# A two-tile closing stage, another order of the low parts of W, fewer dummy matmuls and later filler blocks in a fused attention and mixture-of-experts layer

**Profile.** One profiled execution on the slowest core, in us unless ns is written; L12 is line 12 of the kernel. 1 busy time (PEld: TensorE's weight loads), 2 busy tenths in 40 slices (PEclk: granted clock), 3 DMA queues, 4 the chain that ended last, 5 costly groups with the idle time before them and its releaser, 6 DMA issues. The chain is left out here.

```text
span 217.7 us, 4008 instructions
## 1 busy us (share of the span) xinstructions
PE 184.8 (85%) x1203; PEld 137.1 (63%) x1203; DVE 150.6 (69%) x452; ACT 97.0 (45%) x287; POOL 136.3 (63%) x125
## 2 busy tenths in 40 slices
PE   7999989369989989999899999998998399999000
PEld 7988879369755556555556565654564189999000
DVE  6867777999416467486657656958376875994994
ACT  2387588283534565355554435463537322222000
POOL 3369679864476778887768786788647740009900
PEclk9999999997999999999999999999999769999855
DMA  4999999996167899999998999899998459999255
GB/s 138 362 354 397 397 418 417 378 297 140 27 189 197 209 267 240 257 222 247 279 279 236 208 309 246 216 231 265 247 224 192 67 93 274 376 391 385 85 193 194
DMA packets 36733, 55.20 MB, mean 254 GB/s; under 512 B 5796, under 2 KB 28006, under 8 KB 36712
## 3 DMA queue, kind: packets, MB, share of 16 engines
q1 hardware_dynamic: 27328, 42.87, 59.1%
q0 software_dynamic: 6144, 9.44, 23.5%
q10 hardware_dynamic: 3240, 2.63, 3.7%
HBM read 37.36 MB, written 17.56 MB: 252 GB/s over the span
## 5 line engine op out<-in xcount | busy, mean ns | idle before, releaser
L586 POOL DMA_INDIRECT expert_sums<-eo,to_row x32 | 53.3, 1665 | 21.9 <-ACT eo L714 15.3
L954 PE MATMUL ps<-gu,gxT 128*64 128x192 f32 x256 | 27.9, 338 | 1.4 <-ACT gxT L692 1.1
L565 POOL DMA_INDIRECT gx<-token_rows,from_row x16 | 16.1, 1009 | 10.3 <-DVEq L1097 5.8
L769 PE MATMUL ps<-wT_hi,xT_lo 128*128 128x256 f32 (+1 forms) x64 | 22.2, 347 | 0.0
L769 PE MATMUL ps<-wT_hi,xT_hi 128*128 128x256 f32 (+1 forms) x64 | 22.1, 346 | 0.0
L769 PE MATMUL ps<-wT_lo,xT_hi 128*128 128x256 f32 (+1 forms) x64 | 22.1, 345 | 0.0
L987 PE MATMUL ps<-dn,hidT 96*64 96x256 f32 x128 | 21.3, 412 | 0.0
L954 PEld LDWEIGHTS ps<-gu,gxT 128*64 128x64 f32 x256 | 15.7, 136 | 7.9 <-issue 4.4
L714 ACT ACTIVATE eo<-ps 128x256 f32<-128x256 f32 x32 | 12.2, 382 | 18.0 <-PE ps L987 18.0
L769 PE MATMUL ps<-bias_hl,ones 128*128 128x256 f32 (+1 forms) x32 | 13.6, 424 | 6.9 <-ACT q L604 5.3
L610 ACT ACTIVATE v<-ps 128x256 f32<-128x256 f32 x16 | 6.1, 384 | 24.8 <-PE ps L769 24.8
(11 more groups left out here) (183 smaller groups left out, 518.4 us busy)
## 6 DMA issues: line engine op xcount, KB each, us to landing
gu<-_L_ffn_gate_up_proj_dram SPq DMA_DIRECT2D x64, 192.0 KB, 4.3
expert_sums<-zeros SPq DMA_DIRECT2D x10, 640.0 KB, 8.3
dn<-in_L_ffn_down_proj_dram SPq DMA_DIRECT2D x32, 192.0 KB, 4.3
x<-in_L_attn_X_dram SPq DMA_DIRECT2D x4, 512.0 KB, 6.0
token_rows<-q SPq DMA_DIRECT2D x4, 512.0 KB, 7.0
expert_sums<-q SPq DMA_DIRECT2D x4, 512.0 KB, 7.6
wT_hi<-expert_sums SPq DMA_DIRECT2D x8, 256.0 KB, 6.6
wT_lo<-expert_sums SPq DMA_DIRECT2D x8, 256.0 KB, 7.9
```

The source lines that it names most:

```text
L565: pool.indirect_dma_start(gx_row[i % GX], None, rows[:, :], bass.IndirectOffsetOnAxis(ap=from_row[:, i:i + 1], axis=0)).then_inc(gx_in[i % ...
L586: pool.indirect_dma_start(sums[:, :], bass.IndirectOffsetOnAxis(ap=to_row[:, i:i + 1], axis=0), eo[:, i % 4, :], None, compute_op=ALU.add) ...
L769: mm = pe.matmul(o, a, b, start=(m == 0), stop=(m == len(mms) - 1))
L954: mm = pe.matmul(ps[CAP * e:CAP * e + CAP, B_H, 0:2 * I], gxT[:, i % 2, kd, CAP * e:CAP * e + CAP], gu[:, i % NW, e, kd, :], start=(kd == ...
```

**Old kernel.**

| what | us |
|---|---|
| time, median of three runs | 220.37 |
| profiled execution, its own time | 219.48 |
| its span in the profile | 217.7 |
| PE busy in 40 to 50 us / 50 to 60 us | 4.74 / 9.91 |
| PE busy in 65 to 100 us / 100 to 150 us / 150 to 165 us | 34.02 / 47.90 / 14.82 |
| PE busy in 165 to 170 us / 170 to 175 us | 3.41 / 1.97 |
| granted clock in 170 to 175 us / 175 to 180 us / 180 to 200 us | 0.65 / 0.67 / 1.00 |
| PE in the closing stage, one tile (0.59 + 0.22 + 0.71 in the chain of waits) | 1.52 |
| busy share of the DMA engines in 180 to 200 us | 0.99 to 1.06 |
| last DVE add ends | 214.8 |

**Reference program.**

```python
xn = layernorm(x)
Q, K, V = split(xn @ W_in.T + b_in);  Q, K = rope(Q, 128), rope(K, 128)
A = sum over the 1024 tokens of (K / |K|) * V           # one row of 256 per sequence
attn = (A * Q) @ W_out.T + b_out + xn
scores = softmax(xn @ gate_w.T);  the 6 best of 64 experts per token
# an expert takes at most 64 tokens, two experts make a pair of 128 rows
routed = sum over chosen experts of score * (silu(xn @ Wg) * (xn @ Wu)) @ Wd      # 256 -> 96 -> 256
shared = (silu(xn @ Sg.T) * (xn @ Su.T)) @ Sd.T                                   # 256 -> 192 -> 256
out = x + attn + routed + shared
```

**Patch.** The closing stage works in eight steps of two tiles: one transposing group of four, one ACT copy of 512 columns, one low part of 512, and two output tiles in one PSUM bank. The DVE adds two table parts a step: table 0, and then the first four parts of table 1. The POOL no longer adds to x; it adds table 2 into table 1 for parts 4 to 7. The token sums and the scaled W_out of the second sequence (`token_sums(1)`, `scale_wout(1)`) move from pair 31 behind the first two dense tiles. On the POOL the low parts of W stand ahead of the score sums. Ten of the dummy matmuls (`keep_warm`) go. The lists that place K, V, up blocks and their followers run to later pairs.

```diff
-KEEP_WARM = {"gate": 5, "x": (0, 2, 2, 2), "logits": (2, 2, 1, 1)}
+KEEP_WARM = {"gate": 5, "x": (0, 0, 0, 0), "logits": (2, 0, 0, 0)}
-LATER = 4
+STEPS = NT // PART
+LATER = 2
+POOLED = 4
-KV_AT = (0, 1, 3, 5, 7, 8, 11, 13, 14, 17, 19, 20, 23, 25, 26)
-UP_AT = (2, 6, 9, 12, 15, 18, 21, 24, 27)
-HID_AT = (0, 10, 19, 28)
-SPLIT_AT = (4, 12, 22, 29)
-SCALE_AT = (18, 31)
-NORM_AT = (5, 13, 21, 27)
+KV_AT = (0, 1, 3, 5, 7, 9, 11, 14, 15, 18, 20, 22, 24, 27, 28)
+UP_AT = (2, 6, 10, 13, 16, 19, 23, 26, 29)
+HID_AT = (0, 12, 21, 30)
+SPLIT_AT = (4, 17, 25, 31)
+SCALE_AT = 18
+NORM_AT = (5, 13, 22, 29)
...
-    pool_order += [("sum", 0)] + [("w", 3), ("w", 4), ("w", 1), ("w", 2)]
+    pool_order += [("w", 3), ("w", 4), ("w", 1), ("w", 2), ("sum", 0)]
...
-            pool.wait_ge(part_sum, NT // PART)
-            for n in range(NT // PART):
-                part = slice(PART * n, PART * n + PART)
+            for n in range(POOLED, STEPS):
                 pool.wait_ge(sum_in[1][n], 16)
-                pool.wait_ge(dadd_ok, PART * n + PART)
-                pool.tensor_tensor(x[:, part, :], x[:, part, :], sum_part(1, n), ALU.add).then_inc(half_sum, 1)
+                pool.wait_ge(sum_in[2][n], 16)
+                pool.tensor_tensor(sum_part(1, n), sum_part(1, n), sum_part(2, n), ALU.add).then_inc(half_sum, 1)
...
+            def token_sums(s):
+                pe.wait_ge(a_ok, SEQ_TILES * (s + 1))
...
             for t in range(NT):
                 shared_down(t)
-                if t + 1 < NT:
-                    q_transposes(t + 1)
+                if t % PART == 0 and t + PART < NT:
+                    q_transposes(t // PART + 1)
                 dense(t)
+                if t == PART - 1:
+                    token_sums(1)
...
-                        for t in tiles(NORM_AT.index(i - 2 - late))[2 * late:2 * late + 2]:
+                        for t in tiles(NORM_AT.index(i - 2 - late))[2 * late:2 * late + 2 if i + 1 < NP else TG]:
                             accumulate(t)
...
+            def add_table(c, n, dense_added, added):
+                dve.wait_ge(sum_in[c][n], 16)
+                if dense_added:
+                    dve.wait_ge(dadd_ok, dense_added)
+                if added:
+                    dve.wait_ge(part_sum, added)
+                return dve.tensor_tensor(part(n), part(n), sum_part(c, n), ALU.add)
...
+            first = [(0, n) for n in range(STEPS)] + [(1, n) for n in range(POOLED)]
+            issued = 0
+            q_low(0)
+            for u in range(STEPS):
+                if u + 1 < STEPS:
+                    q_low(u + 1)
+                if u == 1:
+                    scale_wout(1)
+                if u:
+                    add_dense(u - 1, issued)
+                if u >= LATER:
+                    for c, n in first[2 * (u - LATER):2 * (u - LATER) + 2]:
+                        add_table(c, n, u, max(issued - 1, 0)).then_inc(part_sum, 1)
+                        issued += 1
+            add_dense(STEPS - 1, issued)
+            for n in range(STEPS + 1):
+                if n < STEPS:
+                    if n >= POOLED:
+                        dve.wait_ge(half_sum, n - POOLED + 1)
+                    add_table(1 if n >= POOLED else 2, n, STEPS, issued).then_inc(part_sum, 1)
                 if n:
+                    add_table(3, n - 1, STEPS, issued + n).then_inc(total_ok, 1)
```

More of the change, by code:

```diff
@@ L107 @@
     FILL[2 * _t + 1].append(("rotq", _t))
-for _s in range(2):
-    FILL[SCALE_AT[_s]].append(("scale", _s))
+FILL[SCALE_AT].append(("scale", 0))
 def build(nc, X, W_in, b_in, W_out, b_out, gate_w, gate_up, down, sh_gate, sh_up, sh_down,
@@ L237, in build @@
         sh_hid = sb("sh_hid", [P, 2, GT])
-        qT_hi = sb("qT_hi", [P, 2, KD, P], F32R)
-        qT_lo = sb("qT_lo", [P, 2, KD, P], F32R)
+        qT_hi = sb("qT_hi", [P, 2, PART, KD, P], F32R)
+        qT_lo = sb("qT_lo", [P, 2, PART, KD, P], F32R)
         gu = sb("gu", [P, NW, 2, KD, 2 * I])
@@ L457, in _ @@
             for n in range(NT // PART):
-                sp.wait_ge(dense_ok, TG * (n // 4) + TG)
+                sp.wait_ge(dense_ok, (TG * (n // 4) + TG) // PART)
                 load_sum(sp, 2, n)
@@ L699, in silu, with q_high @@
                 act.activation(sg[:, :], ps[:, B_H, 0:I], ACT.Silu).then_inc(sg_ok, 1)
[L701 to L705, removed]
+            def q_high(u):
+                act.wait_ge(qt_ok, u + 1)
+                if u >= 2:
+                    act.wait_ge(dense_ok, u - 1)
+                act.activation(qT_hi[:, u % 2, :, :, :].rearrange("p n k c -> p (n k c)"), ps[:, B_QT[u % 2], :],
                                ACT.Copy).then_inc(qhi_ok, 1)
@@ L750, in _ @@
                 output(i)
-            for t in range(NT):
-                q_high(t)
+            for u in range(STEPS):
+                q_high(u)
             for n in range(NT // PART):
@@ L905, in gx_transposes, with q_transposes, out_bank @@
                 tr.then_inc(gtr_ok, 1)
-            def q_transposes(t):
-                pe.wait_ge(qrot_ok, t + 1)
+            def q_transposes(u):
+                pe.wait_ge(qrot_ok, PART * u + PART)
                 pe.wait_ge(shid_ok, 2 * NG)
[L910 to L914, removed]
+                if u >= 2:
+                    pe.wait_ge(qhi_ok, u - 1)
+                    pe.wait_ge(qlo_ok, u - 1)
+                for n in range(PART):
+                    for kd in range(KD):
+                        at = D * n + P * kd
+                        tr = pe.transpose(ps[:, B_QT[u % 2], at:at + P], q[:, PART * u + n, P * kd:P * kd + P], ident[:, :])
                 tr.then_inc(qt_ok, 1)
+            def out_bank(t):
+                return ps[:, B_OUT[t // PART % 2], D * (t % PART):D * (t % PART) + D]
             def dense(t):
[L918 to L921, removed]
+                u, n, s = t // PART, t % PART, t // SEQ_TILES
+                pe.wait_ge(qlo_ok, u + 1)
+                pe.wait_ge(woa_ok, 1 + s)
+                mms = [(a[:, u % 2, n, kd, :], b[:, s, kd, :])
                         for kd in range(KD) for a, b in passes(qT_hi, qT_lo, woA_hi, woA_lo)]
                 for m, (a, b) in enumerate(mms):
-                    mm = pe.matmul(ps[:, B_OUT[t % 2], 0:D], a, b, start=False, stop=(m == len(mms) - 1))
-                mm.then_inc(dense_ok, 1)
+                    mm = pe.matmul(out_bank(t), a, b, start=False, stop=(m == len(mms) - 1))
+                if n == PART - 1:
+                    mm.then_inc(dense_ok, 1)
             def shared_down(t):
@@ L938, in shared_down @@
                     pe.wait_ge(kv_ok, NT)
-                if t >= 2:
-                    pe.wait_ge(dadd_ok, t - 1)
+                if t % PART == 0 and t >= 2 * PART:
+                    pe.wait_ge(dadd_ok, t // PART - 1)
                 mms = list(passes(hi0, lo0, sdT_hi[:, 0, :], sdT_lo[:, 0, :]))
@@ L943, in shared_down @@
                 for m, (a, b) in enumerate(mms):
-                    pe.matmul(ps[:, B_OUT[t % 2], 0:D], a, b, start=(m == 0), stop=False)
+                    pe.matmul(out_bank(t), a, b, start=(m == 0), stop=False)
             def up(i):
@@ L956, in up @@
                 mm.then_inc(up_ok, 1)
+            def token_sums(s):
+                pe.wait_ge(a_ok, SEQ_TILES * (s + 1))
+                if s:
+                    pe.wait_ge(acol_ok, s)
+                for kd in range(KD):
+                    mm = pe.matmul(ps[:, B_A, kd:kd + 1], acc[:, s, P * kd:P * kd + P], ones[:, 0:1].bitcast(F32),
+                                   start=True, stop=True)
+                mm.then_inc(aT_ok, 1)
             gx_transposes(0)
@@ L972, in _ @@
                     elif f[0] == "scale":
[L973 to L979, removed]
+                        token_sums(f[1])
                     elif f[0] == "up":
@@ L1169, in hidden, with q_low, part, add_dense @@
                 h.then_inc(hid_ok, 1)
[L1171 to L1181, removed]
-                    dve.wait_ge(part_sum, added)
-                dve.tensor_tensor(x[:, t, :], ps[:, B_OUT[t % 2], 0:D], x[:, t, :], ALU.add).then_inc(dadd_ok, 1)
+            def q_low(u):
+                dve.wait_ge(qhi_ok, u + 1)
+                if u >= 2:
+                    dve.wait_ge(dense_ok, u - 1)
+                dve.tensor_tensor(qT_lo[:, u % 2, :, :, :].rearrange("p n k c -> p (n k c)"), ps[:, B_QT[u % 2], :],
+                                  qT_hi[:, u % 2, :, :, :].rearrange("p n k c -> p (n k c)").bitcast(F32),
+                                  ALU.subtract).then_inc(qlo_ok, 1)
+            def part(n):
+                return x[:, PART * n:PART * n + PART, :]
+            def add_dense(u, added):
+                dve.wait_ge(dense_ok, u + 1)
+                if added:
+                    dve.wait_ge(part_sum, added)
+                dve.tensor_tensor(part(u), ps[:, B_OUT[u % 2], :].rearrange("p (n d) -> p n d", n=PART), part(u),
+                                  ALU.add).then_inc(dadd_ok, 1)
```

(7 more changed lines are left out.)

**After the run.** Slower: a run takes 2.7% more time than it did.

The changed kernel takes 226.73 us (median of four runs, 226.14 to 228.19) against 220.75 us for the kernel before on the same chip: ratio 1.0269, 95% interval 1.0194 to 1.0343. It is slower by 6 us. The profiled execution took 226.81 us, its span is 224.2 us against 217.7.

The account below looks back on a forecast made before the run. Three stretches were taken to set the end: routing, the end of the pairs (DVE-limited) and the tail, with the dense stretch held by the PE. 220.4 - 1.7 - 1.5 - 1.5 = 215.7 us, 8 times in 10 between 212.8 and 219.0.

Parts of the forecast that it names:

- The step that failed first: Dense stretch: the PE holds it at 1.52 us a tile; the DVE's four operations of about 0.6 us fit into 3.04 us.
- The second step that failed: End of the pairs, DVE-limited: PE blocks spread into idle time and scaling moved behind the first dense tiles gain 1.5 us.
- The third step that failed: Routing stretch: with low parts of W first, the PE is through its query blocks before slots exists; gain about 1.7 us.
- The score sums stayed ahead of the reciprocal: Routing stretch: sums end near 46 us instead of 40.8, still ahead of the reciprocal at 47.44, so nothing is given back.
- The fourth step that failed: Tail: POOL adds moved beside the last dense steps save 1.5 us of the 3.3 us by which three DVE adds are slowed.
- The way to slower that was named: Fewer dummies and earlier PE idling before the first pair halve the clock over some 6 us of PE work, bringing 222 us.
- the forecast gain: Whole kernel: 1.7 us in routing, 1.5 at the end of the pairs and 1.5 in the tail, from 220.4 to 215.7 us.

**Why the prediction was wrong.**

**The main cause: the order of work on the DVE around the rebuilt closing stage.** The changed kernel is 2.7% slower (226.73 us against 220.75). With two pieces of DVE work put elsewhere in the engine's order and nothing else altered, it takes 220.31 us, ratio 1.0003 (0.9968 to 1.0038) to the kernel before. One piece: the add that empties a PSUM bank put ahead of the next low part of Q and of the scaling of W_out gives a ratio of 1.0139 alone (223.11 us). The other: the first low part of Q put ahead of the last split and the last rotation gives 1.0155 alone (222.62 us). Each takes back about half of the loss of 1.0269.

**The step that failed first: that the PE holds the dense stretch at 1.52 us a tile, as the DVE's four operations of a two-tile step fit into 3.04 us.** The busy sums were right in most steps: the products take 3.04 us, and four operations of about 0.6 us fit (not in the last steps, where two of them meet the POOL and the step took 3.68 us). What was left out is which operation the PE waits for. A step's products go into the PSUM bank that the add of two steps ago empties. On the DVE that add stood behind the low part of Q for the step itself, which waits for ACT's copy, which waits for transposes that the PE issues only after it has begun the step before. This ring takes 3.38 us (first products at 192.09 and 195.47 us). In the second step the scaling of W_out, about 2 us, stood ahead of the add as well, and behind it the PE idled 2.00 us. With the add ahead of low part and scaling, steps measured 3.04 us and the stand was gone.

**The second step that failed: a gain of 1.5 us at the end of the pairs, where the DVE is the limit.** The first low part of Q came 0.63 us later (177.86 against 177.23 us). The prediction had named the last split and four accumulations as standing ahead of it, and then counted a gain all the same. PE work did end earlier: the first transpose of the closing stage moved from 176.09 to 172.91 us. But the DVE was the limit, as the prediction itself said, and its work ahead of that low part grew: from the expert hidden of pair 31 to the low part it was 3.9 us before (173.32 to 177.23) and 7.2 us after (170.69 to 177.86). The scaling left; the hidden of the shared expert, four accumulations and the last split came. So the PE stood 4.04 us, and the granted clock was 0.62 from 180 to 185 us: products of 256 columns started 0.21 us apart instead of 0.12, that is at 1.2 instead of 2.4 GHz, and the first step took 5.85 us. The kernel before had a stretch at the lower level too, from 174.0 to 178.3 us, but mostly over the work ahead of its first product with W_out; now it covered the first step. With the low part ahead of split and rotation the stand was 1.22 us, the clock stayed at 1.00, and the step took 3.51 us.

**The third step that failed: that the PE is through its query blocks before the lists exist, 1.7 us.** The score sums stayed ahead of the reciprocal, as forecast. The DVE's lists were ready 1.9 us earlier, which the prediction had not counted; the DVE has this lead at its first long round of max (32.62 instead of 34.52 us), before the POOL's reordered work begins at 35.30 us, so it goes with the dummies that were left out, though no run took them alone. But the gain in the trace is 0.1 us (`from_row` at 56.48 instead of 56.60 us), and the first stage's part of the change alone, in the kernel before, gave a ratio of 0.9967 (0.9928 to 1.0007). ACT takes its work in order: behind the copy of the eleventh block of Q stands the issue of the scores, which waits, by way of the POOL, for the reciprocal that the DVE makes after its fifth round. ACT stood 5.89 us, the PE without free banks 5.09 us, and the three blocks of Q that the PE had left ran at a granted clock of 0.59 from 50 to 55 us in the changed kernel. The wait for the POOL, 4.10 us before, had covered most of the wait for the scores. The Trainium skill's "PSUM — Partial Sum Buffer", in "Engine vs sequencer instructions", says that the queues of ScalarE, VectorE and GpSimd are strict first-in first-out; the trace agrees, by that stand of 5.89 us in front of copies whose data were ready.

**The fourth step that failed: that 1.5 us of the 3.3 us of contention between POOL and DVE are saved.** Moved in the main rather than saved: two DVE adds beside the POOL took 2.40 and 2.60 us instead of 1.29, in the last closing steps. With the POOL's adds left out the stretch from the last product to the last add was 11.2 us instead of 12.6, so 1.4 us of contention remain there, and from the last product to the last add the change gained 0.6 us (12.6 against 13.2). With both orders mended the POOL's adds fall into the closing adds again, and the DVE's adds take 3.3 us more than alone, all that was there before the change. The Trainium skill's "SBUF — State Buffer", in "Who interferes with whom", says that a DVE instruction with two inputs in SBUF contends with a GpSimd instruction that reads SBUF; the trace agrees, and the add with one input in PSUM, at 205.08 us beside a POOL add, kept its 0.68 us.

**The way to slower that was named,** a lower clock in the first stage and ahead of the first pair, is half seen: the clock did fall ahead of the first pair (0.59 from 50 to 55 us, 0.80 before), yet the first gather's rows were ready 0.1 us earlier. The low clock that cost time lay elsewhere, in the first closing step. That the kernel got slower at all was given a chance of 0.07, and not for the reason that made it so.

**What is left of the forecast gain.** Mended in both places the kernel is level with the one before, not 4.7 us quicker. The first stage gave next to nothing, and the contention came back whole. The earlier end of the pairs did show in that trace, the quickest of ten (first low part of Q at 174.15 against 177.23 us), but not in the median; the runs do not say why.

**Open:** whether the lists cost anything by themselves (225.04 us with the old ones, ratio 1.0241, an interval almost wholly within the change's), what the ten dummies do by themselves, and why the kernel with both orders mended spreads from 217.86 to 222.26 us over ten runs. The stand behind the second step and the longer later steps were removed by one edit, and only the trace tells them apart.

**What to carry to other kernels.**

When two tiles are merged into one step, count the ring and not only the sums: follow a PSUM bank from the add that frees it back through every instruction ahead of that add in its engine's order, and put the operation that another engine waits for first. Work moved out of a critical stretch gains only if it lands behind what the next stage needs first; here four accumulations and a split landed ahead of the first low part, and a scaling ahead of the add that frees a bank. An idle stretch of the PE can be paid twice, once as a stand and once more as products at half the clock behind it: here 4.04 us of standing, and a first step of 5.85 us instead of 3.51.

**What the runs showed of the hardware that was not expected.**

A stand of 4.04 us ahead of the closing stage was followed by a granted clock of 0.62 over five microseconds, while the same stage after a stand of 1.22 us kept 1.00. The length of the stand alone did not decide it: behind the second step a stand of 2.00 us was followed by 1.00 in the changed kernel, and one of 1.99 us by 0.50 (186 to 189 us) in the changed kernel with the old lists. DVE adds with both inputs in SBUF took about 1.7 us beside a POOL add and 0.6 alone, while the add with one input from PSUM was untouched (0.68 us), so the same POOL work can be dear or free by what the DVE does at that moment.
